# Reordered VectorE, GpSimd and ScalarE queues in an adaLN block, with y's statistics transferred by ScalarE's own DMA queue

**Profiler page.** One profiled execution on the slowest core, in us unless ns is written; L12 is line 12 of the kernel. 1 busy time (PEld: TensorE's weight loads), 2 busy tenths in 40 slices (PEclk: granted clock), 3 DMA queues, 4 the chain that ended last, 5 costly groups with the idle time before them and its releaser, 6 DMA issues.

```text
span 617.1 us, 9209 instructions
## 1 busy us (share of the span) xinstructions
PE 581.6 (94%) x3409; PEld 504.3 (82%) x3409; DVE 496.2 (80%) x869; ACT 411.4 (67%) x585; POOL 309.0 (50%) x262
## 2 busy tenths in 40 slices
PE   8987989999999999999999998999999999969996
PEld 7765878888888798888888887898978888868876
DVE  5688589799896979879797978979698997846567
ACT  4444948767785877678586867868577677645560
POOL 2664824737263474726356471636547262432445
PEclk8999999999999999999999999999999999979998
DMA  8412554646645464464645475363645463020102
GB/s 346 169 75 103 144 110 160 165 141 171 183 126 145 158 176 151 125 206 125 155 162 140 170 142 201 110 189 119 165 172 132 141 163 112 27 76 2 44 1 69
DMA packets 104653, 84.37 MB, mean 137 GB/s; under 512 B 66192, under 2 KB 91808, under 8 KB 104352
## 3 DMA queue, kind: packets, MB, share of 16 engines
q1 hardware_dynamic: 104320, 82.98, 46.0%
q10 hardware_dynamic: 288, 0.79, 0.3%
HBM read 46.94 MB, written 22.67 MB: 113 GB/s over the span
## 4 chain that ended last, share of the span: by engine, by line
DVE 40%; DMA 20%; ACT 14%; PE 12%; POOL 6%; issue 6%; SPq 1%; DVEq 0%; POOLq 0%; ACTq 0%
DMA m<-m_planes 9%; DMA m_planes<-by_token 8%; DVE spikes L938 5%; DVE state L946 5%; DVE z_lo L990 4%; ACT m L697 3%; DVE m_tok L925 3%; ACT h L716 3%; PE fc_ps L1203 3%; PE pair L1250 3%; DVE stats_m L869 3%; DVE spikes L935 3%; DVE h_lo L995 3%; DVE y L889 3%; ACT h_hi L726 2%
## 5 line engine op out<-in xcount | busy, mean ns | idle before, releaser
L497 POOL TENSOR_TENSOR sq_lo<-hidden_f,sq_hi 128x512 fp32r<-128x512 f32 x97 | 130.8, 1363 | 187.4 <-ACT sq_hi L667 185.5
L1250 PE MATMUL drive<-proj_hi,sq_hi 128*128 128x256 f32 x480 | 137.7, 287 | 9.9 <-DVE sq_lo L1019 9.8
L1250 PE MATMUL drive<-proj_lo,sq_hi 128*128 128x256 f32 x480 | 135.4, 282 | 0.0
L1250 PE MATMUL drive<-proj_hi,sq_lo 128*128 128x256 f32 x480 | 135.3, 282 | 0.0
L1203 PE MATMUL fc_ps<-m_hi,fc_hi 128*128 128x512 f32 x256 | 101.9, 398 | 0.9 <-ACT hidden_f L653 0.5
L1250 PEld LDWEIGHTS drive<-proj_hi,sq_hi 128*128 128x128 f32 x480 | 91.1, 190 | 13.9 <-DVE sq_lo L1019 12.7
L1203 PE MATMUL fc_ps<-m_hi,fc_lo 128*128 128x512 f32 x256 | 101.1, 395 | 0.0
L1250 PEld LDWEIGHTS drive<-proj_lo,sq_hi 128*128 128x128 f32 x480 | 91.2, 190 | 0.6
L1250 PEld LDWEIGHTS drive<-proj_hi,sq_lo 128*128 128x128 f32 x480 | 91.1, 190 | 0.0
L653 ACT ACTIVATE hidden_f<-fc_ps 128x512 f32<-128x512 f32 x128 | 74.7, 584 | 22.7 <-PE fc_ps L1203 22.6
L667 ACT ACTIVATE sq_hi<-hidden_f 128x512 fp32r<-128x512 f32 x128 | 80.7, 630 | 4.0 <-DVE hidden_f L1014 0.5
(11 more groups left out here) (146 smaller groups left out, 1183.7 us busy)
## 6 DMA issues: line engine op xcount, KB each, us to landing
xt<-x_tok SPq DMA_DIRECT2D x16, 512.0 KB, 5.4
xr<-x_tok SPq DMA_DIRECT2D x16, 512.0 KB, 7.1
out_tok<-x SPq DMA_DIRECT2D x15, 512.0 KB, 4.8
h<-x_ch SPq DMA_DIRECT2D x14, 512.0 KB, 6.2
rows_x<-stat_rows_x SPq DMA_DIRECT2D x14, 512.0 KB, 4.4
m_planes<-by_token SPq DMA_DIRECT2D x14, 512.0 KB, 3.2
y_planes<-by_token SPq DMA_DIRECT2D x13, 512.0 KB, 2.8
rows_y<-stat_rows_y SPq DMA_DIRECT2D x13, 512.0 KB, 4.3
```

The costliest lines, as they stand in the source:

```text
L497: nc.gpsimd.tensor_tensor(sq_lo[:, k, :], sq[:, k % SQ, :], sq_hi[:, k, :].bitcast(F32), ALU.subtract).then_inc(sq_lo_ready, 1)
L1250: last = nc.tensor.matmul(out[:, c * D:(c + 1) * D], x[:, c * P:(c + 1) * P], w, start=start and i == 0, stop=stop and i == len(weights) - 1)
```

**Starting point.**

- median of 3 runs: 618.68 us (617.14 to 620.76)
- the profiled execution: its time / its span: 619.36 us / 617.1 us
- PE busy: 581.6 us, 94%
- VectorE (DVE) busy: 496.2 us, 80%
- ScalarE (ACT) busy: 411.4 us, 67%
- GpSimd (POOL) busy: 309.0 us, 50%
- mean granted TensorE clock: 0.986
- chain that ended last: DVE 40%, DMA 20%, ACT 14%, PE 12%, POOL 6%, issue 6%

**Computes.**

```python
mod = (_silu(L0_c) @ L0_wmod).reshape(L0_c.shape[0], 6, 1, -1)
sa, ca, ga, sb, cb, gb = (mod[:, 0], mod[:, 1], mod[:, 2], mod[:, 3], mod[:, 4], mod[:, 5])
ga = (2 * (ga >= 0) - 1) * jnp.maximum(jnp.abs(ga), 0.25)
gb = (2 * (gb >= 0) - 1) * jnp.maximum(jnp.abs(gb), 0.25)
h = _layernorm(x, axis=-1) * (1 + ca) + sa
# attention on h: q = h Wq', v = h Wv', state[t] = decay * state[t-1] + v[t]
#   y = layernorm(q * state) * gamma + beta;  y = y * silu(h Wg');  out = y Wo'
x = x + ga * attention(h)
h = _layernorm(x, axis=-1) * (1 + cb) + sb
# ffn on h: drive = square(relu(h Wfc')) Wproj'
#   five times: mem = 0.9 * mem + drive - (mem > 1);  the result is the mean of (mem > 1)
x = x + gb * ffn(h)
```

**Modification.** On VectorE the second spike pass moves from before the scan to behind q times state, the others follow by one place, and passes 3 and 4 and the scaling of the count now stand ahead of `normalise_m`; `wo_low` and the normalisation of y move ahead of `h_low`. On GpSimd the low half of chunk 3 moves ahead of m's inverse standard deviation and that of chunk 5 behind y's. On ScalarE `gating` moves ahead of `m_to_halves`. y's statistics leave SyncE's queue: ScalarE issues the transfer out between chunks 6 and 7 and the broadcast back behind chunk 7.

```diff
--- before.py
+++ after.py
@@ -458,9 +458,6 @@
                     sp.wait_ge(gains_out, 32)
                 if s % 2 == 0 and live(s, 0):
                     load_gb(s // 2)
-                if live(s, A) and not goes_back("y", s):
-                    statistics_out("y", s + A)
-                    statistics_in("y", s + A)
                 if live(s, E):
                     store(s + E, (p + E) % RING)
                 if live(s, S):
@@ -545,6 +542,7 @@
                     upper_plane(s)
                 if live(s, 0):
                     low(s, 2)
+                    low(s, 3)
                 if live(s, B):
                     inverse_std("m", s + B)
                 if live(s, B) and goes_back("m", s):
@@ -552,10 +550,11 @@
                 elif live(s, B):
                     upper_m(s)
                 if live(s, 0):
-                    for k in range(3, EARLY):
-                        low(s, k)
+                    low(s, 4)
                 if live(s, A):
                     inverse_std("y", s + A)
+                if live(s, 0):
+                    low(s, 5)
                 if ends(s):
                     low(s, EARLY)
                 if live(s, S):
@@ -730,6 +729,15 @@
                 wait(act, m_halves_out, 16 * (s + B - FIRST["m"]))
                 wait(act, m_tok_ready, s + B + 1)
                 nc.scalar.activation(m_halves[:, :, 0, :], m_bits(0), ACT.Copy).then_inc(m_halves_ready, 1)
+
+            def y_statistics_out(t):
+                act.wait_ge(rstd_ready["y"], t + 1)
+                act.dma_start(stat_rows["y"].rearrange("j (p c) -> p j c", c=C), moments["y"][:, :, :])\
+                    .then_inc(rows_out["y"], 16)
+
+            def y_statistics_in(t):
+                act.wait_ge(rows_out["y"], (t + 1 - FIRST["y"]) * 16)
+                act.dma_start(rows["y"][:, :, :], stat_rows["y"].partition_broadcast(P)).then_inc(rows_in["y"], 16)
 
             def y_to_planes(s):
 
@@ -768,13 +776,18 @@
                 if live(s, 0):
                     for k in range(3, 6):
                         hidden(s, k)
+                if live(s, A):
+                    gating(s)
                 if live(s, B) and not goes_back("m", s):
                     m_to_halves(s)
-                if live(s, A):
-                    gating(s)
-                if live(s, 0):
-                    for k in range(6, F):
-                        hidden(s, k)
+                if live(s, 0):
+                    hidden(s, 6)
+                if live(s, A) and not goes_back("y", s):
+                    y_statistics_out(s + A)
+                if live(s, 0):
+                    hidden(s, 7)
+                if live(s, A) and not goes_back("y", s):
+                    y_statistics_in(s + A)
                 if live(s, B) and not goes_back("m", s):
                     modulate_m(s, p)
                     m_high(s, p)
@@ -1056,17 +1069,13 @@
                     gated(s)
                 if live(s, E):
                     spike_pass(s, 0)
-                if last_z:
-                    z_low(s)
                 if live(s, B) and not last_z:
                     gated(s)
-                if live(s, E):
-                    spike_pass(s, 1)
                 if starts(s):
                     stats_of("x", s - 1, 1)
                 if live(s, A) and not starts(s):
                     scan(s, p, [0])
-                if live(s, B) and not last_z:
+                if live(s, B):
                     z_low(s)
                 if live(s, A) and not starts(s):
                     scan(s, p, [1])
@@ -1079,19 +1088,19 @@
                 if starts(s):
                     ffn_gain_rows()
                 if live(s, E):
+                    spike_pass(s, 1)
                     spike_pass(s, 2)
-                    spike_pass(s, 3)
                 if live(s, B):
                     attn_residual(s, p)
                     stats_of("m", s, p)
                     stats_settled("m", s)
                     moments_of("m")
                 if live(s, E):
+                    spike_pass(s, 3)
                     spike_pass(s, 4)
+                    scale_count(s)
                 if live(s, B):
                     normalise_m(s, p)
-                if live(s, E):
-                    scale_count(s)
                 if ends(s):
                     last_hidden(s)
                     chunk_low(s, F - 1)
@@ -1115,16 +1124,16 @@
                     scale("x", s, 1)
                 if s % 2 == 0 and live(s, A):
                     wo_times_gain(s // 2 + 1)
+                if live(s, A) and goes_back("y", s):
+                    normalise_by_token("y", s, p)
                 if live(s, B):
                     m_low(s, p)
+                if s % 2 == 0 and live(s, A):
+                    wo_low(s // 2 + 1)
+                if live(s, A) and not goes_back("y", s):
+                    normalise("y", s, p)
                 if live(s, X):
                     h_low(s)
-                if s % 2 == 0 and live(s, A):
-                    wo_low(s // 2 + 1)
-                if live(s, A) and goes_back("y", s):
-                    normalise_by_token("y", s, p)
-                if live(s, A) and not goes_back("y", s):
-                    normalise("y", s, p)
 
 
             stats_of("x", -4, 0)
```

**Forecast.** It took a nearly full PE and a 34.5 us slot loop through VectorE and DMA as bounds. The loop's -0.5 us over 13 slots gave -6.5 us, ScalarE's cost +1: 618.7 - 6.5 + 1 = 613 us, range 605 to 622.

**Outcome.** New time over old: 1.0396, so slower.

The changed kernel takes 643.25 us (median of 4 runs, 639.1 to 647.36) against 618.55 us before (4 runs, 617.14 to 620.76). The ratio is 1.0396, with a 95% interval of 1.0321 to 1.0471. The profiled execution took 642.26 us and has a span of 640.0 us.

The account below looks back on a forecast made before the run.

Parts of the forecast that it names:

- the loop that sets the period of a slot: Steady-state chain through VectorE and DMA, from one first spike pass to the next: 34.5 us, beside a nearly full PE.
- the loop's two transfers: Between m_tok and ScalarE's modulation in each slot: two transfers, counted at 2.95 and 4.21 us.
- 1 us over the whole kernel: Cost counted for PE waiting on chunk 7's later low half, after about 2 us of PE slack.
- y's normalisation: On VectorE, it fills the 1.27 us wait for h's high half, returning about 1.0 us a slot.
- the earlier z low half: A spike pass of 1.14 us less stands ahead of it, so PE's wait of 0.8 us there goes.
- the later m_tok: Spikes 3, 4 and scaling precede it on VectorE: plus 1.65, minus 1.14, so 0.5 us later a slot.
- ScalarE's stall: Behind chunk 6, waiting for y's rstd: 1 us, plus 0.4 to 1.6 us of issue; chunk 7 some 2 us later.
- The feared way to slower: Chunk 7's high half over 2 us late each slot, PE's period up 0.5 us, 625 us; chance of slower overall 0.20.

**Why the prediction was wrong.**

**The main cause.** The change starts the transfer of y's moments to DRAM (4 KB) 0.4 to 0.9 us ahead of the transposing load, which brings m back from DRAM to channel-major order, where it used to start 1.7 to 2.9 us behind it. The load then lands in 6.51 us instead of 4.46 us in the mean, and it lies on the loop that sets the period of a slot. With y's statistics back on SyncE behind the load, and every other part of the change kept, the load takes 4.45 us and the kernel 615.72 us, 27.5 us less than the changed kernel's 643.25 us. Twelve loads on the chain times 2.05 us are 24.6 us of that. The rest is not accounted for; PE's granted clock was 0.977 in the changed kernel and 0.993 with the statistics put back. The reordered queues by themselves gain about 4 us, so the kernel lost 24.7 us in all (618.55 to 643.25 us).

**The step that failed.** The prediction took the loop's two transfers at their times of the old trace (2.95 and 4.21 us) and charged the new way of sending y's statistics only for ScalarE's time: a stall of 1 us, an issue of 0.4 to 1.6 us, 1 us over the whole kernel. It worked out that y's rstd (its inverse standard deviation), and with it the transfer out, would be ready at about 362.2 us of the old trace and did not set that beside the issue of the transposing load, which stands there at 362.55 us. So it could be read that the two would meet. What the meeting costs could not: in the old trace the transfer out always starts at least 1.7 us behind the load. The runs showed a load 2.05 us longer in the mean where the forecast had nothing.

**Which part of the statistics slows the load.** With the transfer out at the same moment but on SyncE, ahead of the load in the same queue, the loads took 5.73 us and the kernel 636.11 us. With the broadcast of the rows put off until the load had landed, they took 5.78 us. So about 1.3 of the 2.05 us come from the 4 KB transfer out standing ahead of the load, whichever queue it comes by, and 0.7 us from the 512 KB broadcast, which in three of twelve slots ran beside the load for most of its flight. With only y's statistics moved to ScalarE and the old orders kept, the transfer out started behind the load, and the load's time fell with the distance: 5.2 to 5.3 us at 0.5 to 0.8 us, 4.4 to 4.8 us at 1.2 us, and mostly 4.1 to 4.2 us from 1.7 us on. The Trainium skill, "DMA: Bandwidth & Descriptors", section "Queues, rings and completion order", says that SyncE and ScalarE own one ring each on the same sixteen DMA engines and no engines of their own, and that an engine takes turns between its rings. The traces agree with the first: ScalarE's queue bought the load no room, with 5.78 us where the transfer out came by it and 5.73 us where it came by SyncE's. No run here shows the turns.

**The gain of the orders.** The prediction had y's normalisation, the earlier z low half and the later m_tok at -0.5 us a slot, -6.5 us in all. The kernel with the orders alone took 615.72 against 619.71 us, so -4.0 us. The sign of the total was right, but by luck, for this step failed as well. In the steady slots no gain is seen: from the third transposing load of m to the last one it took 395.6 instead of 392.1 us (one execution of each). PE's wait for z's low half went away as forecast (4.7 us between 100 and 560 us), but PE then stood 9.9 us for h's low half, before which y's normalisation and `wo_low` now stand; in even slots `wo_low` waits for ScalarE's high half of Wo (10.8 us in six slots). The sum had no term for either wait. What was gained lies in the last slots, 67.9 instead of 76.1 us from the start of the last load of m to the end. There PE had waited 6.0 us for the last tile's y, which is normalised by token; the change moves that step ahead of m's low half, and the wait is gone. The prediction doesn't mention it.

**ScalarE's stall.** Forecast at about 1 us a slot behind chunk 6, it is 14.1 us in twelve slots, 1.2 us each. It was not the main thing that made the kernel slower: PE waited 0.7 us for VectorE's low halves between 100 and 560 us. In the whole run it waited 9.2 us for GpSimd's low half instead, which the new order puts behind y's inverse standard deviation, where before it had waited 9.8 us for VectorE's; the two cancel. The feared way to slower, chunk 7 coming more than 2 us late and about 625 us, is what happens when y's statistics are moved and all the queues keep their old order. That kernel took 640.39 us, ScalarE stood 35.2 us in twelve slots and PE 25.4 us. The new orders kept this out of the changed kernel, which was then slower by another way. That GpSimd's order did it, with the low half of chunk 5 behind y's inverse standard deviation, is read from the traces (GpSimd comes to y's moments 0.1 to 0.7 us after they are ready, and 0.2 to 2.0 us after with the old orders); no run changed it alone.

**What stays open.** Why a 4 KB transfer ahead of a transposing load makes it 1.3 us longer is not shown. It may be its packets in the engines, or the making of the load's descriptors, since the load's issue grows as well (3.11 against 1.95 us in the median). A long issue isn't needed for it, though: the changed kernel's load at 116.87 us was issued in 1.99 us and landed after 5.74 us, and with the transfer out on SyncE ahead of the load two loads issued in 1.90 and 1.65 us landed after 5.26 and 6.72 us. The steps of single loads by 1.5 us, which the kernel before has too, are not explained either. Two runs would tell more, and were not tried: the transfer out on ScalarE's queue but behind chunk 7, and a transfer out of one partition at the same moment.

**What to carry to other kernels.**

When a transfer is started earlier or from another engine, lay its new start beside the transfers on the critical loop, in us of the old trace, before its issuing engine's time is counted. A small transfer that isn't urgent belongs behind the urgent one: here the order of two issues in one queue was worth 20.4 us of 636.11 us. And where one queue waits for a value in mid-work, look at the queue that makes the value: with the old orders ScalarE's stall was 2.9 us a slot, with the new ones 1.2 us. At last, compare the steady slots and the last ones apart: here a total of -4.0 us was no gain in the slots between and a gain of 8.2 us at the end.

**What the runs showed of the hardware.**

A transposing load of 512 KB is sensitive to a transfer of 4 KB issued about when it is. With the 4 KB issued up to 0.9 us earlier, it landed after 5.7 to 5.8 us in the mean, from either queue, and its issue on SyncE took 3.0 to 3.1 us in the median instead of 1.95 us. With the 4 KB issued 1.7 to 2.9 us behind it, it landed after 4.46 us in the mean; with 0.5 and 0.8 us behind, after 5.3 and 5.2 us. Where a 512 KB broadcast was issued 1.2 to 2.3 us into it as well, it took 7.41 to 9.79 us, and 5.19 to 6.78 us in the same slots without the broadcast.
